# Attention and SwiGLU on one core: score banks split three and one, side banks cut from three to two

### Which function is being tuned?

```python
def layer(x):                                   # x: (8, 512, 128)
    x = x + attn(layernorm(x))
    return x + ffn(layernorm(x))

def attn(x):
    q, k, v = (x @ W + b for W, b in ((Wq, bq), (Wk, bk), (Wv, bv)))   # (b, s, 16, 8) each
    q, k, v = (head_layernorm(z) * scale + bias for z in (q, k, v))
    probs = softmax(einsum('bqhd,bkhd->bhqk', q, k) * 8 ** -0.5)
    return einsum('bhqk,bkhd->bqhd', probs, v).reshape(b, s, 128) @ Wo + bo

def ffn(x):                                     # 384 hidden, weights int / 127
    return (silu(x @ wg.T) * (x @ wu.T)) @ wd.T
```

### What does the change do?

Scores get five banks: three that one exp reads together, and two that the fourth head uses in turn, by the parity of the unit, with an exp of its own. Pieces get two banks instead of three, with a new table of banks; `b_onT` goes ahead of `e_xT`; V of sequence 0 goes to the bank of the sums. VectorE's list has a new order, and GpSimd squares V only once the normalised input of the turn is written. Some last-turn places move to the new bank.

```diff
-SIDE = {..., 3: ["e_xT", "b_onT"], ...}
+SIDE = {..., 3: ["b_onT", "e_xT"], ...}
-BANK = {"a_v": 1, "a_rq": 2, "b_OT1": 0, "a_rk": 1, "e_xT": 0, "b_onT": 2, "b_Wo": 1, "e_q": 2, "e_k": 0, "b_x2T": 1,
-        "b_g0": 2, "b_u0": 0, "b_g1": 1, "c_OT0": 2, "b_u1": 0, "b_g2": 1, "b_u2": 2, "b_d0": 0}
+BANK = {"a_v": 0, "a_rq": 1, "b_OT1": 1, "a_rk": 0, "b_onT": 1, "e_xT": 0, "b_Wo": 0, "e_q": 1, "e_k": 0, "b_x2T": 1,
+        "b_g0": 0, "b_u0": 1, "b_g1": 1, "c_OT0": 0, "b_u1": 0, "b_g2": 1, "b_u2": 0, "b_d0": 1}
...
-        scores = ps("scores", [P, 4, S])
+        scores = ps("scores", [P, TRIPLE + 2, S])          # TRIPLE = 3
         oacc = ps("oacc", [P, S])
-        side = ps("side", [P, 3, S])
+        side = ps("side", [P, 2, S])
...
     # GpSimd, each turn
                     norm_power(i + 2, mv1, ve1, rs1, mv1_done, ve1_done, rs1_done)
+                    pool.wait_ge(xn_done, NT * (i + 3))
                 if "a" in PHASES[phase]:
                     v_squares(i + 1)
...
     # ScalarE, each unit
                     for c in range(2):
                         act.wait_ge(qk_done, 2 * NU * i + 2 * u + c + 1)
-                        act.activation(probs[:, kt, 2 * c:2 * c + 2, :], scores[:, 2 * c:2 * c + 2, :], ACT.Exp)\
-                           .then_inc(exp_done, 1)
+                        if c == 0:
+                            out, src = probs[:, kt, 0:TRIPLE, :], scores[:, 0:TRIPLE, :]
+                        else:
+                            out, src = probs[:, kt, TRIPLE, :], scores[:, TRIPLE + u % 2, :]
+                        act.activation(out, src, ACT.Exp).then_inc(exp_done, 1)
...
     # TensorE, each unit
-            def scores_of(i, u, c):
+            def scores_of(i, u):
                 g, kt = u // NT, u % NT
-                at_least(pe, exp_done, 2 * NU * i + 2 * u + c - 1)
-                for j in (2 * c, 2 * c + 1):
+                at_least(pe, exp_done, 2 * NU * i + 2 * u - 1)
+                for j in range(NG):
                     r = slice(STRIP * j, STRIP * (j + 1))
-                    last = pe.matmul(scores[:, j, :], kst[r, g, kt * P:(kt + 1) * P], qst[r, g, :],
-                                     start=True, stop=True)
-                last.then_inc(qk_done, 1)
+                    last = pe.matmul(scores[:, j if j < TRIPLE else TRIPLE + u % 2, :], kst[r, g, kt * P:(kt + 1) * P],
+                                     qst[r, g, :], start=True, stop=True)
+                    if j >= TRIPLE - 1:
+                        last.then_inc(qk_done, 1)
...
     # VectorE, each steady turn
                 if ahead:
                     affined(i + 1, 1)
-                    first_part(i + 1)
                 if behind:
                     copy_onT(i - 1)
                 if early:
                     copy_xT(i + 2)
+                if ahead:
+                    first_part(i + 1)
...
+                if behind:
+                    copy_x2T(i - 1)
                 if ahead:
                     sums_v(i + 1)
                 if behind:
-                    copy_x2T(i - 1)
+                    silu(i - 1, 0, side[:, BANK["b_g0"], :])
+                if behind:
+                    times_up(i - 1, 0, side[:, BANK["b_u0"], :])
                 if early:
                     sums_qk(i + 2)
+                divide(i, 0)
+                if behind:
+                    silu_up(i - 1, 1)
                 if early:
                     dve.wait_ge(hv_done, i + 3)
                 if ahead:
                     dve.wait_ge(hv_v_done, i + 2)
                     rsqrt_begin(i + 2)
                 if behind:
-                    silu_up(i - 1, 0)
-                divide(i, 0)
-                if behind:
-                    silu_up(i - 1, 1)
+                    silu_up(i - 1, 2)
                 if ahead:
                     rsqrt_end(i + 2)
                 if early:
                     heads_normed(i + 2)
-                if behind:
-                    silu_up(i - 1, 2)
```

More of the change, by code:

```diff
@@ L42 @@
 STRIP = 32
+TRIPLE = NG - 1
 HC = HD + 1
@@ L67 @@
 PART_DMAS = sum(len(p) for p in PLACES)
-SIDE = {0: ["a_v"], 1: ["a_rq"], 2: ["b_OT1", "a_rk"], 3: ["e_xT", "b_onT"], 4: ["b_Wo"], 5: ["e_q"], 6: ["e_k"],
+SIDE = {0: ["a_v"], 1: ["a_rq"], 2: ["b_OT1", "a_rk"], 3: ["b_onT", "e_xT"], 4: ["b_Wo"], 5: ["e_q"], 6: ["e_k"],
         7: ["b_x2T"], 8: ["b_g0"], 9: ["b_u0"], 10: ["b_g1", "c_OT0"], 11: ["b_u1"],
         12: ["b_g2"], 13: ["b_u2"], 14: ["b_d0"], 15: ["b_d1"]}
-BANK = {"a_v": 1, "a_rq": 2, "b_OT1": 0, "a_rk": 1, "e_xT": 0, "b_onT": 2, "b_Wo": 1, "e_q": 2, "e_k": 0, "b_x2T": 1,
-        "b_g0": 2, "b_u0": 0, "b_g1": 1, "c_OT0": 2, "b_u1": 0, "b_g2": 1, "b_u2": 2, "b_d0": 0}
+BANK = {"a_v": 0, "a_rq": 1, "b_OT1": 1, "a_rk": 0, "b_onT": 1, "e_xT": 0, "b_Wo": 0, "e_q": 1, "e_k": 0, "b_x2T": 1,
+        "b_g0": 0, "b_u0": 1, "b_g1": 1, "c_OT0": 0, "b_u1": 0, "b_g2": 1, "b_u2": 0, "b_d0": 1}
 FIRST_SIDE = {1: ["f_xT"], 2: ["f_q"], 3: ["f_k"], 4: ["a_v"], 6: ["e_xT"], 8: ["a_rq"], 9: ["a_rk", "e_q"], 10: ["e_k"],
               11: ["c_OT0"]}
-BANK.update({"f_xT": 0, "f_q": 2, "f_k": 0})
+BANK.update({"f_xT": 0, "f_q": 1, "f_k": 0})
 SECOND_HALVES = {"b_d1": "b_d0"}
@@ L84 @@
 TURNS_AHEAD = {"e": 2, "f": 1, "a": 1, "c": 0, "b": -1}
+IN_SUMS = ("a_v", 0)
 PROLOGUE = [("e_xT", -2), ("e_q", -2), ("e_k", -2), ("a_v", -1), ("a_rq", -1), ("a_rk", -1)]
@@ L113, in occupants_before @@
     if phase == "first":
-        p, turn = [(p, turn) for p, turn in PROLOGUE if same_bank(p)][-1]
+        p, turn = [(p, turn) for p, turn in PROLOGUE if same_bank(p) and (p, sequence_of(p, turn)) != IN_SUMS][-1]
         return [(p, sequence_of(p, turn))]
@@ L123, in occupant_in_prologue @@
     piece = PROLOGUE[k][0]
-    same = [(p, turn) for p, turn in PROLOGUE[:k] if BANK[p] == BANK[piece]]
+    if (piece, sequence_of(*PROLOGUE[k])) == IN_SUMS:
+        return []
+    same = [(p, turn) for p, turn in PROLOGUE[:k]
+            if BANK[p] == BANK[piece] and (p, sequence_of(p, turn)) != IN_SUMS]
     return [(p, sequence_of(p, turn)) for p, turn in same[-1:]]
@@ L364, in build, with bank_of @@
         read_out.update({f"u{j}": (h_done, NF, j) for j in range(NF)})
+        def bank_of(piece, b):
+            return oacc[:, :] if isinstance(b, int) and (piece, b) == IN_SUMS else side[:, BANK[piece], :]
         x_t = x_d.rearrange("b (p t) d -> b p t d", t=NT)
@@ L375, in build @@
         Wos = [scores[:, 0, :], scores[:, 3, :]]
-        x2Ts = [side[:, 2, :], oacc[:, :]]
+        x2Ts = [scores[:, 4, :], oacc[:, :]]
         last_gates = [scores[:, j, :] for j in range(NF)]
         last_ups = [scores[:, 3, :], side[:, 0, :], side[:, 1, :]]
-        last_downs = [oacc[:, 0:D], side[:, 2, 0:D], scores[:, 0, 0:D], scores[:, 3, 0:D]]
+        last_downs = [oacc[:, 0:D], scores[:, 4, 0:D], scores[:, 0, 0:D], scores[:, 3, 0:D]]
         HALF_TILES = NT // 2
@@ L784, in output_bias_product, with bank_free @@
                 pe.matmul(oacc[:, 0:D], vb_rep[:, :], wo_raw[:, :], start=True, stop=True).then_inc(bo2_filled, 1)
-            def bank_free(occupants, piece):
+            def bank_free(occupants, piece, b_of_piece):
                 for p, b in occupants:
@@ L792, in bank_free @@
                     at_least(pe, done, per_sequence * b + place + 1)
-                return side[:, BANK[piece], :]
+                return bank_of(piece, b_of_piece)
             def transposes(dst, src, tiles=range(NT)):
@@ L809, in piece @@
                 b = sequence_of(name, i)
-                bank = bank_free(occupants, SECOND_HALVES.get(name, name))
+                bank = bank_free(occupants, SECOND_HALVES.get(name, name), b)
                 if what == "xT":
@@ L921, in turn @@
                     todo = [p for p in slots_of(phase).get(u, []) if p[0] in PHASES[phase]]
-                    scores_of(i, u, 0)
-                    scores_of(i, u, 1)
+                    scores_of(i, u)
                     if phase == "first" and u == 0:
-                        keep_warm(WARM_UNIT, side[:, 0, 0:P])
+                        keep_warm(WARM_UNIT, scores[:, TRIPLE + 1, 0:P])
                     if phase == "first" and u == 1:
@@ L1084, in centred_v @@
                 dve.tensor_tensor(out=v_c[:, :, :],
-                                  in0=side[:, BANK["a_v"], :].rearrange("p (t d) -> p t d", t=NT),
+                                  in0=bank_of("a_v", b).rearrange("p (t d) -> p t d", t=NT),
                                   in1=wqkv[:, 5, :].unsqueeze(1).broadcast_to((P, NT, D)), op=ALU.add)\
@@ L1336, in turn @@
                     ln1_stats(i + 2)
-                if phase != "first":
-                    fill_v(i, 1)
+                fill_v(i, 1)
                 if ahead:
```

### What does the profiler show before the change?

One profiled execution on the slowest core, in us unless ns is written; L12 is line 12 of the kernel. 1 busy time (PEld: TensorE's weight loads), 2 busy tenths in 40 slices (PEclk: granted clock), 3 DMA queues, 4 the chain that ended last, 5 costly groups with the idle time before them and its releaser, 6 DMA issues.

```text
span 356.7 us, 10171 instructions
## 1 busy us (share of the span) xinstructions
PE 335.7 (94%) x3943; PEld 150.1 (42%) x3943; DVE 228.9 (64%) x592; ACT 280.4 (79%) x325; POOL 59.3 (17%) x106
## 2 busy tenths in 40 slices
PE   7489998999999999999999999999998998899997
PEld 7384342352255324442345325442342223322576
DVE  4985878876848854976768864885646561333255
ACT  1418989889878987899888987898889897898611
POOL 6752100320021200420041100320022100020020
PEclk9969999999999999999999999999999999999999
DMA  3534012322022300323022300231022302100000
GB/s 79 175 111 122 30 60 92 91 91 90 0 93 92 119 2 2 118 88 88 0 88 88 118 0 26 92 109 38 0 91 90 90 0 93 29 3 2 22 9 29
DMA packets 22947, 22.84 MB, mean 64 GB/s; under 512 B 3200, under 2 KB 19968, under 8 KB 22912
## 3 DMA queue, kind: packets, MB, share of 16 engines
q1 hardware_dynamic: 21200, 21.23, 19.0%
q10 hardware_dynamic: 1712, 1.15, 1.0%
HBM read 13.45 MB, written 8.65 MB: 62 GB/s over the span
## 4 chain that ended last, share of the span: by engine, by line
PE 60%; ACT 21%; issue 11%; DVE 4%; ACTq 1%; POOL 1%; DMA 1%; POOLq 0%; DVEq 0%
PE oacc L874 22%; ACT probs L731 18%; PE side L804 16%; PE scores L860 10%; PE side L797 7%; PE scores L771 2%; ACT osb L697 2%; PE scores L966 1%; ACT qk_sq L701 1%; DVE x2n L1049 1%; DMA kst<-parts 1%; POOL rs L539 0%; PE side L966 0%; ACT th L692 0%; ACTq L730 0%
## 5 line engine op out<-in xcount | busy, mean ns | idle before, releaser
L731 ACT ACTIVATE probs<-scores 128x1024 f32<-128x1024 f32 x256 | 247.9, 1029 | 41.5 <-PE scores L860 40.6
L874 PE MATMUL oacc<-probs,vaug 128*32 128x512 f32 x1024 | 136.3, 604 | 2.2 <-ACT osb L697 1.7
L860 PE MATMUL scores<-qst,kst 32*128 32x512 f16 x512 | 72.5, 384 | 8.1 <-ACT probs L731 5.5
L860 PEld LDWEIGHTS scores<-qst,kst 32*128 32x128 f16 x512 | 20.1, 91 | 77.8 <-ACT probs L731 61.3
L537 POOL TENSOR_SCALAR ve<-mv 128x4 f32<-128x4 f32 (+1 forms) x17 | 9.0, 529 | 240.6 <-DVE mv L1043 216.7
L874 PEld LDWEIGHTS oacc<-probs,vaug 128*32 128x32 f32 x1024 | 20.5, 107 | 31.7 <-issue 30.1
L804 PEld LDWEIGHTS side<-wqkv,xnT 128*32 128x32 f32 x768 | 21.7, 110 | 13.2 <-issue 13.1
L804 PE MATMUL side<-wqkv,xnT 128*32 128x128 f32 x768 | 25.0, 273 | 0.9 <-DVE xnT L1070 0.9
L1251 DVE TENSOR_TENSOR y<-side,x 128x512 f32<-128x512 f32 x7 | 4.8, 692 | 31.3 <-PE side L804 31.3
L1241 DVE TENSOR_TENSOR hT<-side,ga 128x512 f32<-128x512 f32 x23 | 15.9, 692 | 11.7 <-PE side L804 11.0
L804 PEld LDWEIGHTS side<-wdT,hT 128*32 128x32 f32 x672 | 18.9, 110 | 8.4 <-issue 6.8
(11 more groups left out here) (154 smaller groups left out, 347.5 us busy)
## 6 DMA issues: line engine op xcount, KB each, us to landing
parts_dram<-parts SPq DMA_DIRECT2D x15, 256.0 KB, 2.4
qst<-parts_dram SPq DMA_DIRECT2D x15, 256.0 KB, 2.8
kst<-parts_dram SPq DMA_DIRECT2D x15, 256.0 KB, 3.1
x_in<-in_L_attn_x SPq DMA_DIRECT2D x8, 256.0 KB, 2.7
x_res<-in_L_attn_x SPq DMA_DIRECT2D x8, 256.0 KB, 3.5
parts_dram<-parts SPq DMA_DIRECT2D x15, 128.0 KB, 1.9
out_dram<-y SPq DMA_DIRECT2D x7, 256.0 KB, 2.1
parts_dram<-shift_fill SPq DMA_DIRECT2D x2, 128.0 KB, 4.3
```

The lines of the kernel that those rows point to most:

```text
L731: act.activation(probs[:, kt, 2 * c:2 * c + 2, :], scores[:, 2 * c:2 * c + 2, :], ACT.Exp)\
L860: last = pe.matmul(scores[:, j, :], kst[r, g, kt * P:(kt + 1) * P], qst[r, g, :], start=True, stop=True)
L874: last = pe.matmul(oacc[STRIP * j:STRIP * (j + 1), :], vaug[:, kt, NG * g + j, :], probs[:, kt, j, :], start=first, stop=last_of_half)
```

### How fast was the old version?

| what | value |
|---|---|
| median of 3 runs | 358.9 us (358.27 to 361.02) |
| profiled execution | 358.53 us, its span 356.7 us |
| TensorE matmul busy | 335.7 us, 94% |
| ScalarE busy | 280.4 us, 79% |
| VectorE busy | 228.9 us, 64% |
| GpSimd busy | 59.3 us, 17% |
| 256 exps of 128x1024 | 247.9 us |
| chain that ended last | TensorE 60%, ScalarE 21%, issue 11%, VectorE 4% |
| one steady turn | 39.28 us (final adds at 181.25 and 220.53 us) |

### What did the forecast say?

TensorE and ScalarE were taken to share the limit, 39.28 us in each of six steady turns, partly waiting for each other. Saving 0.93 x 6 = 5.6 us plus some 1.4 gave 358.9 - 7 = 352 us, range 346 to 357.5.

### Did it help?

The edit saved 2.8% of the run time.

| | before | after |
|---|---|---|
| median | 358.79 us (358.27 to 361.02, 4 runs) | 349.01 us (348.57 to 349.40, 4 runs) |
| ratio after to before | | 0.9716, 95% interval 0.9673 to 0.9759 |
| profiled span | 356.7 us | 346.8 us |

What follows compares the result with a forecast made beforehand.

Steps and rivals of the forecast that it cites:

- The exps don't get shorter: On ScalarE, exps of 1536 plus 512 columns cost 1447 + 611 = 2058 ns, the same as two of 1024.
- Four or five units gain, 0.1 to 0.25 us each, a turn of 38.35 us: Stepping through a turn's 16 units: ScalarE limits around units 6 to 9, TensorE at the down projection; only the others gain.
- the floors of both engines: Work per steady turn without mutual waiting: TensorE some 36.9 us, ScalarE 34.7 us, of 39.28 us.
- the forecast's 0.97 and 0.5: ScalarE's assumed us per operation in a turn: 32 exps at 0.97, seven smaller operations at 0.5, together 34.7 us.
- 0.93 x 6, and 1.4 for the first and the last two turns: Whole-kernel gain: 0.93 us in each of six steady turns, 5.6 us, plus some 1.4 us in the first and last two.
- Two banks are just enough: Two banks for pieces look just enough: the next up product, begun at 209.04, must wait for a division ended near 208.8.
- room: On VectorE: late V squares should shorten the four xn operations, 2.82 us beside GpSimd; no time saved was given.
- the forecast's way to the other side: Two or three pieces per turn wait 0.6 to 0.8 us on TensorE for VectorE to empty their bank: 364 us.

### Why was the prediction right on direction and cause, and 3 us short?

Forecast were 352 us (346 to 357.5), faster by over 1% with a chance of 0.71; measured were 349.01 us after 358.79.

**The main cause.** The gain comes from the second bank for the fourth head's scores. Before, half of a unit's scores waited for the last exp of the unit before, and the products with V, the piece and the next scores queued behind them. With two banks in turn no score matmul waits for that exp, only for the long one ahead of it. Just ahead of the first down projection, for example, the four scores took 0.39 us instead of 0.82, and the unit, from its products to the next ones, 2.29 us instead of 2.61 (207.33 to 209.62, against 212.75 to 215.36). The proof is the changed kernel with one bank for the fourth head, whose score then waits for the short exp, and nothing else altered: 360.06 us, no gain (ratio to before 1.0025, 0.9991 to 1.0058). With the scores put back wholly into pairs and all the rest of the change kept it took 359.75 us (1.0006, 0.9986 to 1.0026). The bank is not enough alone: it pays in full only while two banks for pieces suffice (below).

**"The exps don't get shorter": right.** Long and short exp take 1456 + 602 = 2058 ns, as two of 1024 columns did. The forecast's 1447 + 611 had the same sum. ScalarE's busy time stayed at 280 us; it only waits less.

**"Four or five units gain, 0.1 to 0.25 us each, a turn of 38.35 us": too small.** The turn fell from 39.35 to 38.02 us. Start of products to start of products, seven units gained 0.08 to 0.16 us and three 0.23 to 0.32. One of the three only gave back what the unit ahead of it lost: there TensorE now arrives early and waits for ScalarE's copy (0.57 us idle at 197.87), which cost 0.32. So ScalarE was the limit around the copy and the tanh, as forecast, but more of the other units gained than forecast. The mis-sized terms are the floors of both engines, added up from durations. ScalarE's ten exps and four smaller operations around those units would take 11.7 us at the forecast's 0.97 and 0.5; they took 11.48 from start to start, because neighbouring records overlap (a unit with one extra operation: 2.33 us, 193.05 to 195.38, and not 2.44). TensorE's turn was put at 36.9 us; the shortest start-to-start times of each kind of unit in the changed kernel add up to 36.2, an estimate from its timeline. Either would make the forecast turn too long, by 0.33 us in the end; the forecast does not give its working by units, so which did it stays open. (The sum for ScalarE was also added wrongly: 32 x 0.97 + 7 x 0.5 is 34.5, not 34.7.)

**"0.93 x 6, and 1.4 for the first and the last two turns": two slips that partly cancel.** Only five turns (1 to 5) do all pieces; and the last turns, with fewer pieces, gain as much as a full one: 1.32 and 1.52 us from copy to copy in the last two, and 0.86 to the end. Five steady turns at 1.33 make 6.65 us, and the other 3.25 of the span's 9.9 us lie in the first and the last two turns, not 1.4. The second bank makes the gain there too: from the copy in the middle of turn 5 to the end the kernel took 115.3 us before, 111.6 after, and 115.6 with one bank for the fourth head. Why turns with fewer pieces gain as much as a full one no run shows; that ScalarE is late more often in them would explain it.

**"Two banks are just enough": right, but only with the late V squares.** The forecast put a division against an up product, and that held: the division ended at 203.15 + 0.49 = 203.64, the product began at 203.85. The tight place was another. When GpSimd squared V at once, without waiting for the normalised input (xn), the four xn operations of VectorE took 2.81 us instead of 1.11, the scaling of q behind them (the affine) came late, and the transpose of the second half's output waited 1.66 us a turn for the bank that this affine still held: 356.32 us (ratio to before 0.9915, 0.9889 to 0.9940). The forecast called the shorter xn "room" and gave it no price; its price is about 2% of the time, most of the gain. It is no second source of the gain: with the scores in pairs, two banks for pieces and the squares late, the kernel took 359.75 us. The kernel before with late squares alone was not run. So the forecast's way to the other side, two or three pieces a turn waiting 0.6 to 0.8 us for their bank and 364 us, is real as a mechanism: one wait of 1.66 us made a steady turn 39.7 us, longer than before. The time still came out below the kernel before, because the last turns kept their gain (111.8 us from the copy in turn 5 to the end, against 115.3).

**VectorE's new order**, which the forecast gave no time to, is worth nothing that the runs can tell: 349.85 us with the old order and all else changed (ratio 0.9724, 0.9693 to 0.9755).

The Trainium skill (Perfetto Trace Analysis, section Matmuls) advises that independent matmul groups rotate through different PSUM banks, so that one bank's reading overlaps the next group's matmuls. This case agrees: with one bank for the fourth head's scores the kernel took 360.06 us, with two 349.01. The same page (section Matmul Optimizations) also asks that all eight PSUM banks be used; both kernels do, 4 + 1 + 3 and 5 + 1 + 2, so here it decides nothing.

### What carries over to other kernels?

Where two engines take turns on a few PSUM banks, ask which of a unit's writes waits for the last read of the unit before: a second bank for that one slice frees all that queues behind it, even if no operation gets shorter. Before the bank is taken from elsewhere, list for each piece which reader must be through before it may be written; an operation far off the critical path (here GpSimd's squares, beside VectorE's normalisation) can decide whether it is. For sums on an engine that is nearly full take start-to-start times, not durations: added durations made one stretch of ScalarE 0.2 us too long, in a turn whose whole gain was 1.33 us.

### What did the runs show of the hardware?

A VectorE normalisation of 128x128 float32 from SBUF to SBUF took as little as 334 ns and as much as 1324 ns: four together 1.11 us with GpSimd idle, 2.81 us while GpSimd did its two 128x512 operations on SBUF. They were not all slowed alike. In the kernel with early squares the four were:

```profile
186.34 1.06 DVE L1061 TENSOR_SCALAR xn<-x_in,mv,rs 128x128 f32<-128x128 f32 x1 [0.51 <-POOL rs L548]
187.32 1.31 DVE L1061 TENSOR_SCALAR xn<-x_in,mv,rs 128x128 f32<-128x128 f32 x1
188.55 0.33 DVE L1061 TENSOR_SCALAR xn<-x_in,mv,rs 128x128 f32<-128x128 f32 x1
188.81 0.33 DVE L1061 TENSOR_SCALAR xn<-x_in,mv,rs 128x128 f32<-128x128 f32 x1
```

GpSimd's squares ran from 186.28 to 187.32 and its addition from 187.27 to 188.55. The first two normalisations each ended 0.08 us behind one of them, as if held until it was done, and the last two ran at their usual 0.33 us.

The affine, which reads PSUM, took 0.80 us both beside GpSimd's squares (181.58, the changed kernel) and beside nothing (189.06, the kernel with early squares). The Trainium skill (GPSIMD Engine Reference, section Specifications) says that GpSimd shares its SBUF interfaces with VectorE and contends with VectorE instructions in a two-port mode or with two SBUF inputs. The trace agrees so far as the four normalisations took 2.5 times as long together and the PSUM reader no longer; which mode the normalisation ran in no run here shows.
